# Reordering engine queues outside the cross-attention in a one-core, two-layer Perceiver kernel

## The edit

Six places, none of which adds or removes arithmetic:

- DVE's list at the end of self-attention is put in another order, and ACT's `r_copy(2)` goes ahead of `exp_half(3, 1)`.
- POOL adds `beta` to one tile in each of the experts 4 to 7 instead of to all four in expert 4.
- In the mix stage the four 4-row products with `mix_rows` run first, into banks 0 to 3, and the others accumulate on them; the transposes of this stage and the next use banks 4 to 7.
- `lead_up(0)` and `lead_up(1)` of the shared expert go ahead of `square(0)` on ACT, `rest_up(0)` and `rest_up(1)` ahead of `rest_x` on POOL.
- The bias products go ahead of the last `scatter`, whose products then carry `sum_ready`, tile by tile.

```diff
-RANK_AT, ENTER_AT, DVE_FROM = 2, 6, 7
+RANK_AT, ENTER_AT, DVE_FROM, BETA_FROM = 2, 6, 7, 4
...
-        XT_BANK = [(0, 1, 2, 3), (0, 1, 2, 3), (4, 5, 6, 7), (0, 1, 2, 3), (0, 1, 2, 3), (0, 1, 3, 4)]
+        XT_BANK = [(0, 1, 2, 3), (0, 1, 2, 3), (4, 5, 6, 7), (4, 5, 6, 7), (4, 5, 6, 7), (0, 1, 3, 4)]
-        XT_SECOND = {0: 4, 2: 1, 4: 4, 5: 5}
+        XT_SECOND = {0: 4, 2: 1, 4: 0, 5: 5}
...
-                if e == 4:
+                if e == BETA_FROM:
                     pool.wait_ge(affine_loaded, 32)
                     pool.wait_ge(xn_ready, 3 * B)
-                    for t in range(B):
-                        nc.gpsimd.tensor_tensor(x[:, t, :], x[:, t, :], beta, ALU.add).then_inc(beta_added, 1)
+                if 0 <= e - BETA_FROM < B:
+                    t = e - BETA_FROM
+                    nc.gpsimd.tensor_tensor(x[:, t, :], x[:, t, :], beta, ALU.add).then_inc(beta_added, 1)
...
+            rest_up(0)
+            rest_up(1)
             rest_x(B, x1_hi, x1_lo)
-            rest_up(0)
             rest_down(0)
-            rest_up(1)
...
             pT2_copies(2)
+            r_copy(2)
             exp_half(3, 1)
-            r_copy(2)
             pT2_copies(3)
...
+            lead_up(0)
+            lead_up(1)
             square(0)
...
             lead_x(5, B - 1, x1_hi)
-            lead_up(0)
             lead_down(0)
-            lead_up(1)
...
             oT_scaled(0)
-            spread_inverse(1)
             masked_half(2, 0)
             pT2_copies(1)
+            spread_inverse(1)
             masked_half(2, 1)
             qT_copy(3)
             oT_scaled(1)
+            masked_half(3, 0)
+            pT2_copies(2)
             spread_inverse(2)
-            masked_half(3, 0)
+            masked_half(3, 1)
             dve.wait_ge(x_biased, 2 * B)
             out_added(0)
-            pT2_copies(2)
-            masked_half(3, 1)
+            out_added(1)
+            pT2_copies(3)
+            spread_inverse(3)
             oT_scaled(2)
-            out_added(1)
-            spread_inverse(3)
-            pT2_copies(3)
...
-                add_row(t, mix_ready, 4 + t)
+                add_row(t, mix_ready, t)
...
             pe.wait_ge(mixrow_ready, 2)
             for t in range(B):
+                mm(ps[:, t, :], tile_of[:, t, :], mix_rows, 0, KC + 1)
+            for t in range(B):
+                pe.wait_ge(y0_added, B * E0 + t + 1)
                 turn_xn(3, t)
                 xn_turned(3, t)
                 for k in range(KC):
-                    mm(ps[:, 4 + t, :], xnT[:, k, S * t:S * t + S], wm[:, k, :], k, KC + 1)
-                mm(ps[:, 4 + t, :], tile_of[:, t, :], mix_rows, KC, KC + 1).then_inc(mix_ready, 1)
+                    ins = mm(ps[:, t, :], xnT[:, k, S * t:S * t + S], wm[:, k, :], 1 + k, KC + 1)
+                ins.then_inc(mix_ready, 1)
...
-                        ins = nc.tensor.matmul(ps[:, 4 + t, :], put[:, s, S * t:S * t + S], part[:, :], start=False, stop=False)
-                ins.then_inc(scattered, 1)
+                        ins = nc.tensor.matmul(ps[:, 4 + t, :], put[:, s, S * t:S * t + S], part[:, :], start=False,
+                                               stop=final and part is y_lo)
+                    if final:
+                        ins.then_inc(sum_ready, 1)
+                if not final:
+                    ins.then_inc(scattered, 1)
...
             down(0, last + 1)
-            scatter(0, 2)
-
             for t in range(B):
-                nc.tensor.matmul(ps[:, 4 + t, :], gatesT[:, S * t:S * t + S], b2_1[:, :], start=False, stop=True)\
-                    .then_inc(sum_ready, 1)
+                nc.tensor.matmul(ps[:, 4 + t, :], gatesT[:, S * t:S * t + S], b2_1[:, :], start=False, stop=False)
+            scatter(0, 2, True)
```

More of the change, by code:

```diff
@@ L937, in _, with lead_up @@
                 nc.scalar.activation(g_v[:, t, :], ps[:, t, :], ACT.Copy).then_inc(gv_done, 1)
+            def lead_up(n):
+                e, f = divmod(n, FC1)
+                act.wait_ge(m1_loaded[e], 16)
+                nc.scalar.activation(u1_hi[:, n % 2, :, :], m1[e][:, :, P * f:P * f + P], ACT.Copy).then_inc(up_hi_ready, 1)
             def square(t):
@@ L973, in gathered_rows @@
                                      ACT.Copy).then_inc(xg_ready, 1)
[L975 to L979, removed]
             def lead_down(n):
@@ L2149, in down, with scatter @@
                 ins.then_inc(piece_down, FC1)
-            def scatter(s, n):
+            def scatter(s, n, final=False):
                 pe.wait_ge(y_ready, n + 1)
```

## The program it belongs to

```
x += cross_attention(layernorm(x), ctx, mask)         # 16 heads, 2048 keys
x += self_attention(layernorm(x))                     # causal, rotary, 16 heads
x += ffn0(layernorm(x))     # 16 experts of width 128, top 2; each keeps half of the rows;
                            # then layernorm of the sum, * gamma + beta
x += layernorm(x) @ W1.T + mean(ctx) @ W2.T + b       # "mix": one row of means per sequence
x += gated_linear_attention(layernorm(x))             # with an rms norm before Wo
x += ffn1(layernorm(x))     # shared expert of width 2048 and top 3 of 15 experts of width 1024
```

## Where the time went without the edit

| | us |
|---|---|
| median of 3 runs | 1414.82 (1413.09 to 1416.41) |
| the profiled execution | 1416.65 |
| its span, first to last instruction | 1414.9 |
| PE busy in the span | 1346.5 (95%) |
| DVE, ACT, POOL busy | 800.5, 667.9, 378.9 |
| mean granted clock of PE | 0.983 of full |

### One profiled run, no edit

One profiled execution on the slowest core, in us unless ns is written; L12 is line 12 of the kernel. 1 busy time (PEld: TensorE's weight loads), 2 busy tenths in 40 slices (PEclk: granted clock), 3 DMA queues, 4 the chain that ended last, 5 costly groups with the idle time before them and its releaser, 6 DMA issues.

```text
span 1414.9 us, 27146 instructions
## 1 busy us (share of the span) xinstructions
PE 1346.5 (95%) x10566; PEld 1080.4 (76%) x10566; DVE 800.5 (57%) x1736; ACT 667.9 (47%) x1163; POOL 378.9 (27%) x278
## 2 busy tenths in 40 slices
PE   7999989999899999999999889988999999999998
PEld 4979879797797978889644446853468789999996
DVE  3674656746566467754747654574854334444445
ACT  4373542735436364452615643432244446666663
POOL 3412213131130312215033036730026730000021
PEclk9999999999999999999999989999999999999999
DMA  6212112111120212201320321102075369999993
GB/s 236 76 31 62 45 62 75 47 61 31 63 89 32 64 43 79 72 16 61 142 104 1 123 120 60 60 8 112 0 285 87 120 219 356 369 360 356 359 372 126
DMA packets 35984, 176.30 MB, mean 125 GB/s; under 512 B 8929, under 2 KB 9105, under 8 KB 27554
## 3 DMA queue, kind: packets, MB, share of 16 engines
q1 hardware_dynamic: 32930, 166.59, 33.0%
q0 software_dynamic: 2944, 8.17, 1.6%
HBM read 160.55 MB, written 14.20 MB: 124 GB/s over the span
## 4 chain that ended last, share of the span: by engine, by line
PE 39%; DVE 4%; POOL 3%; ACT 3%; issue 2%; DMA 0%; POOLq 0%; ACTq 0%; DVEq 0%
PE ps L1656 20%; PE ps L1689 16%; ACT arena L830 1%; POOL arena L686 1%; PE ps L1664 1%; DVE dU_lo L1613 1%; PE ps L2129 1%; POOL slot_rows L663 0%; PE ps L1779 0%; POOL u_lo L623 0%; POOL x L600 0%; DVE amax L1294 0%; DVE arena L1288 0%; DVE stats L1077 0%; ACT xnT L703 0%
## 5 line engine op out<-in xcount | busy, mean ns | idle before, releaser
L538 POOL TENSOR_TENSOR c_lo<-xn,c_hi 128x1024 fp32r<-128x1024 f32 x64 | 157.1, 2458 | 486.3 <-ACT c_hi L733 486.3
L1656 PE MATMUL ps<-arena 128*128 128x128 f32 (+4 forms) x1680 | 214.5, 299 | 4.8 <-DVE arena L1288 2.7
L1656 PEld LDWEIGHTS ps<-arena 128*128 128x128 f32 (+3 forms) x1680 | 175.4, 179 | 37.7 <-issue 24.2
L1689 PE MATMUL ps<-wv_hi,c_hi 128*128 128x256 f32 x512 | 149.6, 292 | 6.6 <-issue 6.6
L1689 PE MATMUL ps<-wv_lo,c_hi 128*128 128x256 f32 x512 | 146.3, 286 | 0.0
L1689 PE MATMUL ps<-wv_hi,c_lo 128*128 128x256 f32 x512 | 146.2, 286 | 0.0
L1779 PE MATMUL ps<-ident,arena 128*128 128x128 f32 x1024 | 136.2, 279 | 7.8 <-DVE arena L1154 6.1
L1170 DVE CUSTOM_DVE_ANT_0 arena<-ps,arena,mx 128x512 f32<-128x512 f32 x192 | 135.4, 747 | 7.0 <-issue 7.0
L1779 PEld LDWEIGHTS ps<-ident,arena 128*128 128x128 f32 x1024 | 109.8, 141 | 36.4 <-DVE arena L1154 13.4
L1613 DVE TENSOR_TENSOR dU_lo<-arena,dU_hi 128x1024 fp32r<-128x1024 f32 x76 | 88.0, 1220 | 83.7 <-ACT dU_hi L1026 83.7
L750 ACT ACTIVATE arena<-arena,negm 128x2048 f32<-128x2048 f32 x64 | 127.9, 1999 | 11.9 <-DVE negm L1180 11.9
(11 more groups left out here) (291 smaller groups left out, 2635.8 us busy)
## 6 DMA issues: line engine op xcount, KB each, us to landing
arena<-in_m SPq DMA_DIRECT2D x42, 2048.0 KB, 7.9
xn<-in_ctx SPq DMA_DIRECT2D x64, 512.0 KB, 3.5
arena<-in_w SPq DMA_DIRECT2D x8, 1024.0 KB, 7.1
y_rows<-arena SPq DMA_DIRECT2D x1, 7680.0 KB, 36.8
arena<-in_mask SPq DMA_DIRECT2D x4, 1024.0 KB, 4.9
y_rows<-arena SPq DMA_DIRECT2D x16, 256.0 KB, 7.5
arena<-in_wqkv SPq DMA_DIRECT2D x1, 3072.0 KB, 12.9
arena<-in_wm SPq DMA_DIRECT2D x1, 2048.0 KB, 7.3
```

Source lines behind the costliest of these rows:

```text
L538: nc.gpsimd.tensor_tensor(c_lo[:, n % 2, :, :], cx[n % 2], c_hi[:, n % 2, :, :].bitcast(F32), ALU.subtract)\
L1656: return nc.tensor.matmul(out, lhsT, rhs, start=(k == 0), stop=(k == n - 1))
L1689: ins = nc.tensor.matmul(out, x_(k), y_(k), start=start and k == 0 and i == 0, stop=stop and k == chunks - 1 and i == 2)
```

## Timing with the edit

New time over old: 0.9898, so faster.

| | before | after |
|---|---|---|
| median, us | 1415.66 (1413.09 to 1418.61, 6 runs) | 1401.62 (1398.81 to 1404.10, 6 runs) |
| ratio | | 0.9898, 95% interval 0.9879 to 0.9917 |
| profiled execution: span | 1414.9 | 1397.1 |

The change takes 14.04 us off the median; 1400.3 was forecast, and 1395.5 to 1405.0 as the range. A second set of runs of the same kernel (label after2) gave 1401.95 against 1416.29.

A forecast was written before the change was run, and what follows sets the result against it. PE, busy 95% of the span, was taken as the bound. Terms 5.8 + 2.45 + 5.4 + 1.2 + 0.6 = 15.45 us gave 1401.2 from the profiled execution, 1399.4 from the median; middle 1400.3, range 1395.5 to 1405.

The forecast's parts named there:

- C: Mix stage: 4-row products fill PE's pause, 3.7 us, and one low-clock stretch goes, 1.7; 5.4 us, bounds 1.5 and 7.1.
- D: Shared expert: first product no longer waits for `u_lo`; 1.2 us, bounds 0 and 2.9 (with a low-clock stretch less).
- A: Self-attention: `out_rows(2)` comes 4.6 us earlier and gains 1.2 from full clock; 5.8 us, bounds 1.5 and 6.9.
- The mutual wait of PE and DVE: Self-attention rival: `out_added(1)` waits for `out_rows(1)`, gain there falls to 1.5; 1403.7 to 1405.5 us, chance 0.11.
- B: ffn0: beta spread over four experts removes DVE's idle excess over the usual 2.65; 2.45 us, bounds 0.8 and 2.45.
- The prediction's sign of being wrong: Low-clock stretches in the expert stages, or DVE rather than PE setting mix tiles by more than 0.3 us each.
- I credit the first: Mix stage: of two low-clock tiles, 1.7 us each, the first, behind the 4.02 pause, returns to full clock.
- The rival of both low stretches going: Mix stage: both low-clock stretches vanish; sum 17.15, up to 1.7 more; 1395.9 to 1399.5 us, chance 0.15.
- E: End: bias products ahead of the scatter let the first final add start earlier; 0.6 us, bounds 0 and 1.56.
- Passing the gain through the routed loop: Routed loop: time gained before it should pass through, since its first loads are released by shared-expert products.
- The rival at 0.04: Routed loop: weights start no earlier, up to 14.85 us given back, leaving only the end's gain; 1414, chance 0.04.
- a late `lead_up(0)`: Shared expert on ACT: it waits for first weights, delaying `square(0)`; slower beyond 19.7 us delay, 1421 with 25; chance 0.03.

The follow-up runs named there:

- b_two: Kernel before with beta added to two tiles in each of experts 4 and 5; DVE idle 2.68 us behind the first pair, 3.41 behind the second.
- b_only: Kernel before with only beta added by tile, one per expert; median 1413.98 us, ratio 0.9981.
- a_only: Kernel before with only the new self-attention order on DVE and ACT; median 1410.01 us, ratio 0.9958.
- de_only: Kernel before with only the shared expert's first splits ahead and the bias products ahead of the last scatter; median 1414.72 us, ratio 0.9986.
- a_min: Kernel before with only tile 3's copies and row-sum spread moved ahead of tile 2's scaling and adds on DVE; self-attention stretch 50.27 us.
- c_only: Kernel before with only the 4-row products first in the mix stage; median 1412.75 us, ratio 0.9968.
- fill_sel: Changed kernel with five extra overwritten fp32r products in PE's 1.41 us wait ahead of the selection's transpose in ffn0; 1398.65 us, ratio 0.9880.
- a_norc: Changed kernel with ACT's `r_copy(2)` put back behind the last eight exponentials; self-attention stretch 48.35 us, as in the changed kernel.
- both: Changed kernel with row-of-means products over 128 rows and five overwritten products ahead of the selection's transpose; 1395.46 us, ratio 0.9850.

## Review

### Why the prediction came out, step by step

The forecast was 1400.3 and the median 1401.62. The sum of 15.45 stands against 14.04 measured. Two of its steps did not go as written, C and D, and that the total came so near is in part luck.

- **A, 5.8: held.** The stretch is 5.97 shorter, and within 0.03 of that in all eight profiles with the order: 4.80 from the start of `out_rows(2)` (42.16 to 37.36 into the stretch; 4.6 predicted) and 1.22 from its clock (1.2). The part from the clock is not fixed: with the old order `out_rows(2)` took 3.60 in b_two and the stretch 52.96, against 54.17 to 54.35 in four other profiles. The mutual wait of PE and DVE, a rival at 0.11, did not come. The working gave ACT's `r_copy(2)` as the root of the stall; it was so before, but moving it was not needed.
- **B, 2.45: held for the wait.** The one idle time of 5.10 on DVE is gone, 2.45 over the usual; the median falls by 2.36 alone, and ffn0 by 2.43 between the two first profiles. The prediction's sign of being wrong, half clock in the expert stages, did come in after2 and b_only, where it stood longer at the start of ffn0 and took back 1.65; before has a shorter one there too, which the prediction did not price. The spare of 0.4 per expert with one add shows as 0.38. What the working lacked is that POOL also runs ahead by 1.0; one add per expert never draws on it.
- **C, 5.4: the amount about right, by luck; the reason wrong.** Over five profiles of the old stage (before, a_only, b_only, de_only, a_min; b_two, with 39.68 and three tiles at half clock instead of two, left out) it takes 36.85 on average, over the five with 4-row products first (after, after2, c_only, fill_sel, a_norc) 31.55: 5.3, inside the interval of c_only. But the failed step is "I credit the first": the low stretch of the first tile stayed, as 4-row products do not stand in for full ones, and the second went, which I had left in. Nor was the other term right. The time between tiles fell from 6.02 to 4.82, 1.20 for each of the four products, where I had 1.05 and a block that ends late; the block ended in time, so the pause was worth 4.8, not 3.7: with what the tiles lost at half clock taken out, the stretch is 33.4 to 33.7 in the five old profiles and 28.8 where the block ran at full clock (after, fill_sel, a_norc). What the tiles and the block then spent at half clock left, on average, about 0.5 of the 1.7 credited. Two misses of about 1.1 cancelled. The rival of both low stretches going was reached only when the products in the pause had 128 rows.
- **D, 1.2: failed.** "Without it PE starts when `x_lo` is there" is right by itself (1.31 earlier in de_only). But the piece's start at half clock, which I had let in only as something that might go (the bound of 2.9), got longer by 0.56. In both profiles of the changed kernel the logits ahead also ran at half clock (3.32 and 3.33 instead of 2.85), and the stretch is 15.2 instead of 14.9: D gave nothing there. It gave its 0.76 in the run `both`, where the logits ran at full clock.
- **E, 0.6: too small, 1.14.** I took the first add alone, and that one is 0.66 earlier against the last routed product. But before, the other three each waited 0.17 for a bias product, so that the block took 3.27 (1409.17 to 1412.44); now the scatter delivers faster than DVE adds, and it takes 2.48; the first add starts right behind `add_gathered`. The missing term is those 0.79, of which about 0.5 reach the end of the span.
- **Passing the gain through the routed loop: held**, 338.24 before and 338.17 after. The rival at 0.04 fell, and so did that of a late `lead_up(0)`, since ACT's cover was still 4.33 of 5.37.

The sum was 1.4 too large: D gave nothing where 1.2 was counted (in the changed kernel), E 0.5 more, and the linear attention, which no term covered, gave back up to 1.4 in some executions. That these make up the difference in the medians is argued from the profiles, not shown; of the cross-attention's 4.16 between the two profiles nothing is the change's.

### What to carry to other kernels

Where a stall ends on an in-order engine, list what stands between its wait and the work that others want; two calls moved past it here were worth 4 of 6 us in the one execution of a_min. Price an edit that closes a pause of PE with the products that will stand in it: 4-row products filled the time and lost the clock, the same number over 128 rows kept it. And where parts are worth 0.1 to 0.4% each, cut the span at named products and compare stretches, since the total of one profile can be off by 5 us in a stage that nobody changed.

### What the runs showed of the hardware

- A product of 4 rows by 512 took as long as one of 128 rows (3.69 and 3.59 for four), but behind the 4-row block the granted clock fell to 1.2 GHz in five profiles of five (in two of them within the block), and behind the 128-row block in none of three.
- Five fp32r products whose result is thrown away, in a wait of 1.41 us, saved 3.2 us in the stage behind it (85.57 against 88.77); `b2` took 3.66 in all three profiles with them and 4.83 to 6.00 in the eleven without.
- The same instructions took between 707.85 and 712.88 us for the first stage over 14 executions; between 375 and 385 us the granted clock was 1.00 in the two fastest and 0.66 or 0.83 in the others.
